# Part of a subtraction stage moved from VectorE to GpSimd, and PSUM copies moved from ScalarE to VectorE

## The chip, the cores and the metric

The kernel runs on one core of one Trainium2 chip. Its time is the device time of one execution in microseconds. What is compared is the kernel before with the kernel after the change, each in several executions on the same chip. Five engines work side by side and meet only at semaphores: TensorE (PE), VectorE (DVE), ScalarE (ACT), GpSimd (POOL) and SyncE (SP), which issues the transfers here.

## What is computed

The kernel is a decoder of twelve sublayers over an x of 4 sequences of 256 tokens, 128 wide, each sublayer followed by a residual sum and a layer norm. The change lies in the seventh, an attention whose logits come from differences between tokens. Of the reference, this is what matters:

```python
disp = (x @ W_disp).reshape(B, T, nh, bd).transpose(0, 2, 1, 3)
disp_win = _windows(disp, delta)                  # delta = 64 tokens back
strain = disp_win - disp[:, :, :, None, :]
bond_act = gelu(strain @ W_strain + rel_emb @ W_pos)
bond_logits = (bond_act @ W_bond)[..., 0]
damage_act = gelu(strain @ W_dmg + b_dmg)
damage = sigmoid((damage_act @ W_dmg_out)[..., 0] + b_dmg_out[0])
logits = bond_logits - 10.0 * damage
```

Then a masked softmax over the 64 offsets weighs the windows of a value projection.

## The kernel before, in words

`peridynamic` (L2959) has three parts. `peridynamic_project` makes `moved`, the two products of the displacement (one for the bond, one for the damage), with 63 columns of zeros ahead of each sequence. `peridynamic_bonds` (L3053) makes the logits and the damage for every offset, and is the only function that the change touches. `peridynamic_gather` takes the softmax and the weighted sum.

The work of `peridynamic_bonds` is cut into 128 units: 2 groups of heads, 4 blocks of 16 offsets each, 16 units in a block. So there are 8 blocks. A unit is one offset for one group of heads, all four sequences and both products (k = 0 bond, k = 1 damage). A block with small offsets needs all 256 tokens, an earlier one fewer, so that a unit has 208, 224, 240 or 256 tokens per sequence: 1664, 1792, 1920 or 2048 elements per partition for both products, in 32 units each, in blocks 0 and 4, 1 and 5, 2 and 6, 3 and 7.

A unit passes through three engines:

- DVE (L3134) subtracts: `strain` = a window of `moved` minus `moved` at the token itself, one `tensor_tensor` with both inputs in SBUF, into a ring of 4 buffers (`RING`). From unit 4 on it waits until the Gelus of the unit four earlier are done (`gelu_ready`).
- ACT (L3157, L3158) takes two Gelus, one for each product with its bias, into a ring of 3 buffers (`ACTS`). It waits for the strain and, from unit 3 on, until PE has summed the unit three earlier (`summed`).
- PE (L3185) does four small matmuls that sum over the features, into four banks of PSUM (`ps`) in which the 16 units of a block gather.

Once a block's 16 units are summed, three steps move its sums on: **take** (ACT, L3168: four copies from the four banks of PSUM to `rows` in SBUF), **turn** (PE, L3196: sixteen transposes of `rows` into `ps_t`, after the take) and **store** (DVE, L3141: four copies of 512 elements from `ps_t` into `logits` and `damage`). PE may begin the next block only after the take, since the banks are reused (L3180).

The order on every engine comes from one list, `plan` (L3064). The steps of block n lie among the units of block n+1: the take after that block's unit 1, the turn after unit 4, the store after unit 7, and for the last block all three at the end. Each engine walks the list and does its own part in that order.

GpSimd does one thing here: it clears `rows` (L3116), and ACT waits for that before its first unit. Code for a share of GpSimd in the subtraction is there: `by_pool(i)` tells whether unit i is GpSimd's; with `POOL_EVERY = 0` none is. A unit of GpSimd's is two instructions, one for each product, since the loop at L3122 runs over k.

Of the kernel before, what the change touches and what calls it, by code (L numbers as in the profile page):

```python
# [23 lines left out]
ACT = mybir.ActivationFunctionType  # L24
# [4 lines left out]
T = 256  # L29
# [3023 lines left out]
def peridynamic_bonds(m, moved, pos, b_dmg, logits, damage):  # L3053


    nc = m.nc
    G, J, PAD, JB = 2, 64, 63, 16
    NB = J // JB
    RING, ACTS = 4, 3
    units = [(g, jb, p, c) for g in range(G) for jb in range(NB) for p in range(4) for c in range(4)]  # L3060
    blocks = [(g, jb) for g in range(G) for jb in range(NB)]
    NU, NK = len(units), len(blocks)

    plan = []  # L3064
    for i in range(NU):
        plan.append(("unit", i))
        n = i // JB - 1
        if n >= 0 and i % JB in (1, 4, 7):
            plan.append(({1: "take", 4: "turn", 7: "store"}[i % JB], n))
    plan += [(kind, NK - 1) for kind in ("take", "turn", "store")]  # L3070

    def first(jb):

        return PAD + 1 - JB - JB * jb

    POOL_EVERY = 0

    def by_pool(i):

        return POOL_EVERY and i % POOL_EVERY == POOL_EVERY - 1  # L3080

    rank = [sum(by_pool(k) == by_pool(i) for k in range(i + 1)) for i in range(NU)]

    with ExitStack() as ctx:
        place = Place(nc, ctx, "bonds")
        out4 = place.sbuf("out4", [P, 2, 4, 32])
        strain = place.sbuf("strain", [P, RING, 2, B, T])
        act_of = place.sbuf("act_of", [P, ACTS, 2, B, T])
        rows = place.sbuf("rows", [P, 4, 2, T])
        ps = place.psum("ps", [P, 4, BANK])  # L3090
        ps_t = place.psum("ps_t", [P, 2 * TB, 4, 2, 2, JB // 4, 8])
        out4_in = place.counter("out4_in")
        strain_dve = place.counter("strain_dve")
        strain_pool = place.counter("strain_pool")
        gelu_ready = place.counter("gelu_ready")
        summed = place.counter("summed")
        rows_taken = place.counter("rows_taken")
        turned = place.counter("turned")
        stored = place.counter("stored")
        cleared = place.counter("cleared")  # L3100
        block = ctx.enter_context(nc.Block())

        def sides(i):

            g, jb, p, c = units[i]
            j, t0 = jb * JB + 4 * c + p, first(jb)
            both = moved[:, g, :, :, :].rearrange("p b k t -> p k b t")
            return strain[:, i % RING, :, :, t0:T], both[:, :, :, j + t0:j + T], both[:, :, :, PAD + t0:PAD + T]

        @block.sync  # L3110
        def _(sp):
            sp.dma_start(out4[:, :, :, :], m.dram["L2_attn_out4"]).then_inc(out4_in.sem, 16)

        @block.gpsimd
        def _(pool):
            pool.memset(rows[:, :, :, :], 0.0).then_inc(cleared.sem, 1)  # L3116
            for i in range(NU):
                if by_pool(i):
                    if i >= RING:
                        pool.wait_ge(gelu_ready.sem, gelu_ready.nth(i - RING + 1))  # L3120
                    out, window, here = sides(i)
                    for k in range(2):  # L3122
                        ins = pool.tensor_tensor(out[:, k], window[:, k], here[:, k], ALU.subtract)
                    ins.then_inc(strain_pool.sem, 1)

        @block.vector
        def _(dve):
            for kind, i in plan:
                if kind == "unit" and not by_pool(i):

                    if i >= RING:
                        dve.wait_ge(gelu_ready.sem, gelu_ready.nth(i - RING + 1))
                    out, window, here = sides(i)
                    dve.tensor_tensor(out, window, here, ALU.subtract).then_inc(strain_dve.sem, 1)  # L3134
                elif kind == "store":
                    g, jb = blocks[i]
                    dve.wait_ge(turned.sem, turned.nth(i + 1))
                    for k, where in enumerate((logits, damage)):
                        for half in range(2):
                            to = where[:, 4 * half:4 * half + 4, jb * JB:(jb + 1) * JB, g * 8:(g + 1) * 8]  # L3140
                            ins = dve.tensor_copy(to.rearrange("p t (c r) h -> p t c r h", c=4), ps_t[:, :, :, k, half, :, :])  # L3141
                    ins.then_inc(stored.sem, 1)

        @block.scalar
        def _(act):
            act.preload_act_table(ACT.Gelu)
            act.wait_ge(cleared.sem, cleared.nth(1))
            for kind, i in plan:
                if kind == "unit":
                    g, jb, p, c = units[i]  # L3150
                    j, t0 = jb * JB + 4 * c + p, first(jb)
                    side = strain_pool if by_pool(i) else strain_dve
                    act.wait_ge(side.sem, side.nth(rank[i]))

                    if i >= ACTS:
                        act.wait_ge(summed.sem, summed.nth(i - ACTS + 1))
                    act.activation(act_of[:, i % ACTS, 0, :, t0:T], strain[:, i % RING, 0, :, t0:T], ACT.Gelu, bias=pos[:, j:j + 1])  # L3157
                    act.activation(act_of[:, i % ACTS, 1, :, t0:T], strain[:, i % RING, 1, :, t0:T], ACT.Gelu, bias=b_dmg[:, :])\  # L3158
                       .then_inc(gelu_ready.sem, 1)
                elif kind == "take":  # L3160
                    g, jb = blocks[i]
                    t0 = first(jb)
                    act.wait_ge(summed.sem, summed.nth((i + 1) * JB))

                    if i >= 1:
                        act.wait_ge(turned.sem, turned.nth(i))
                    for c in range(4):
                        ins = act.activation(rows[:, c, :, t0:T], ps[:, c, 0:2 * (T - t0)].rearrange("p (b t) -> p b t", b=2), ACT.Copy)  # L3168
                    ins.then_inc(rows_taken.sem, 1)

        @block.tensor
        def _(pe):
            pe.wait_ge(out4_in.sem, out4_in.nth(16))
            for kind, i in plan:
                if kind == "unit":
                    g, jb, p, c = units[i]
                    t0 = first(jb)
                    if i % JB == 0 and i:

                        pe.wait_ge(rows_taken.sem, rows_taken.nth(i // JB))  # L3180
                    pe.wait_ge(gelu_ready.sem, gelu_ready.nth(i + 1))
                    for k in range(2):
                        for half in range(2):
                            part = 32 * (2 * k + half)
                            mm = pe.matmul(ps[part:part + 32, c, 0:2 * (T - t0)], out4[:, k, p, :],  # L3185
                                           act_of[:, i % ACTS, k, 2 * half:2 * half + 2, t0:T], start=(p == 0), stop=(p == 3),
                                           skip_group_check=True)
                    mm.then_inc(summed.sem, 1)
                elif kind == "turn":
                    pe.wait_ge(rows_taken.sem, rows_taken.nth(i + 1))  # L3190

                    if i >= 1:
                        pe.wait_ge(stored.sem, stored.nth(i))
                    for t in range(2 * TB):
                        for c in range(4):
                            mm = pe.transpose(ps_t[:, t, c].rearrange("p k f r h -> p (k f r h)"), rows[:, c, t // TB, (t % TB) * P:(t % TB + 1) * P],  # L3196
                                              m.ident[:, :])
                    mm.then_inc(turned.sem, 1)
# [1353 lines left out]
```

## Time and profile before

| what | us |
|---|---|
| median of three executions | 3975.44 (3934.95 to 3984.34) |
| the profiled execution | 3946.92 |
| its span in the profile | 3945.1 |
| the stretch of `peridynamic_bonds` in it | 1727 to 2018, 291 |
| granted TensorE clock over the span | 0.899 |

The profile lists, for one execution, when each instruction began and ended on its engine. The busy share over the whole span (DVE 66%, PE 84%, ACT 50%, GpSimd 32%) is a mean over twelve sublayers with different limits and tells little of one stage; the stretch of the stage has to be asked for by itself. The chain of work that ended last, on the page, holds only pieces of the last layer norm, each at 0% of the span, so that it does not reach back to the stage either. "Idle before" is the time in which an engine did nothing ahead of an instruction, with the instruction that ended the wait.

### The profile page before, as it was taken

Reading aid. Unit: us, or ns where it says so; the run is one execution under the profiler, and the core shown is the slowest. Engines: PE = TensorE matmul, PEld = TensorE weight load, DVE = VectorE, ACT = ScalarE, POOL = GpSimd, SP = SyncE. Lnnn points to the kernel's source line nnn. Section 1 sums busy time; section 2 is a strip of 40 time slices with the busy share of each in tenths; the row PEclk is TensorE's granted clock in tenths of the full one; section 3 lists DMA queues with packets and bytes.
Section 4 is the critical chain, followed back from the end, with each engine's and each line's share of the span. In section 5 each row is a group of like instructions: output and inputs, shape, how many; then the busy total and the mean of one; then the engine's idle time right before and its main releaser. Section 6 shows DMA issues by size and latency. Waiting matters only on the chain. (4 is left out here: it accounts for less than half of the span.)

```text
span 3945.1 us, 96220 instructions
## 1 busy us (share of the span) xinstructions
PE 3330.3 (84%) x40498; PEld 2337.9 (59%) x40498; DVE 2612.1 (66%) x4510; ACT 1963.8 (50%) x3525; POOL 1267.1 (32%) x842
## 2 busy tenths in 40 slices
PE   7566797999999997765649668999999978999996
PEld 4545665777777776721123345666666666577774
DVE  5124385666666666379977777888888856666653
ACT  1122344555555554359961235656665653255552
POOL 1101304555555553410021236665565621000000
PEclk9577888999999999787868889999999999699996
DMA  1021401000000000810000221111111101010000
GB/s 40 6 70 57 153 1 39 1 10 1 10 1 1 1 1 8 271 45 1 1 5 2 62 69 32 51 54 37 53 50 42 27 19 48 4 22 15 11 1 11
DMA packets 88726, 131.40 MB, mean 33 GB/s; under 512 B 18450, under 2 KB 60106, under 8 KB 87532
## 3 DMA queue, kind: packets, MB, share of 16 engines
q1 hardware_dynamic: 85292, 119.03, 10.6%
q8 instruction: 324, 5.31, 0.6%
q0 software_dynamic: 3008, 6.23, 0.4%
q14 instruction: 102, 0.84, 0.1%
HBM read 86.63 MB, written 10.94 MB: 25 GB/s over the span
## 5 line engine op out<-in xcount | busy, mean ns | idle before, releaser
L2773 POOL TENSOR_TENSOR wide_probs<-wide_probs,wide_factor 128x1024 f32<-128x1024 f32 x128 | 239.6, 1893 | 311.1 <-ACT wide_factor L2734 311.1
L175 POOL TENSOR_TENSOR model_Y<-model_Y,model_X 128x512 f32<-128x512 f32 x12 | 15.2, 1268 | 973.0 <-POOLq L66 973.0
L2280 ACT ACTIVATE narrow_probsT<-narrow_ps_t 128x512 f32<-128x512 f32 (+1 forms) x448 | 232.7, 566 | 185.8 <-PE narrow_ps_t L2184 183.7
L2730 ACT ACTIVATE wide_probs<-wide_ps_s,wide_nm 128x1024 f32<-128x1024 f32 (+1 forms) x256 | 237.2, 926 | 172.5 <-DVE wide_nm L2815 152.8
L2184 PE MATMUL narrow_ps_t<-narrow_Q,second_KQ 32*128 32x256 f32 (+1 forms) x1664 | 286.2, 404 | 3.1 <-ACT narrow_probsT L2280 3.1
L2810 DVE TENSOR_REDUCE wide_nm<-wide_ps_s 128x1 f32<-128x1024 f32 x128 | 155.9, 1219 | 193.7 <-PE wide_ps_s L2616 193.7
L3920 POOL TENSOR_TENSOR local_turn<-local_turn 128x1024 f32<-128x1024 f32 x96 | 226.6, 2368 | 160.6 <-DVE local_turn L3978 160.0
L2335 DVE TENSOR_REDUCE narrow_part<-narrow_ps_s 128x1 f32<-128x512 f32 x384 | 235.8, 681 | 63.5 <-PE narrow_ps_s L2167 63.5
L3134 DVE TENSOR_TENSOR bonds_strain<-peri_in_moved 128x1664 f32<-128x1664 f32 (+3 forms) x128 | 257.0, 2083 | 1.0 <-PEq L66 1.0
L3185 PE MATMUL bonds_ps<-bonds_act_of,bonds_out 128*32 128x448 f32 (+3 forms) x1024 | 158.9, 718 | 111.7 <-ACT bonds_act_of L3158 77.8
L2167 PE MATMUL narrow_ps_s<-second_KQ 32*128 32x512 f32 x768 | 250.4, 663 | 2.3 <-ACT second_KQ L2251 1.0
L2628 PE MATMUL wide_ps<-model_ident,wide_probs 128*128 128x128 f32 (+1 forms) x1664 | 239.0, 274 | 10.8 <-DVE wide_probsT L2820 9.1
L2820 DVE COPY wide_probsT<-wide_ps 128x512 f32<-128x512 f32 x256 | 173.6, 686 | 84.9 <-PE wide_ps L2628 84.0
L2184 PEld LDWEIGHTS narrow_ps_t<-narrow_Q,second_KQ 32*128 32x128 f32 (+1 forms) x1664 | 208.1, 183 | 34.8 <-ACT narrow_probsT L2280 21.5
L2616 PE MATMUL wide_ps_s<-wide_KQ 64*128 64x512 f32 (+1 forms) x1024 | 212.3, 531 | 9.9 <-ACT wide_probs L2730 9.0
L2628 PEld LDWEIGHTS wide_ps<-model_ident,wide_probs 128*128 128x128 f32 (+1 forms) x1664 | 193.3, 139 | 42.7 <-DVE wide_probsT L2820 13.6
L3929 POOL TENSOR_TENSOR local_turn<-local_turn,local_ss 128x1024 f32<-128x1024 f32 x96 | 184.1, 1919 | 83.2 <-ACT local_ss L3864 83.2
L2640 PE MATMUL wide_ps<-wide_probsT,wide_V 128*64 128x128 f32 (+1 forms) x3328 | 195.9, 275 | 0.9 <-DVE wide_probsT L2820 0.9
L3801 PE MATMUL local_ps<-e_wqkv,local_xs 128*128 128x512 f32 x384 | 192.6, 626 | 4.7 <-DVE local_xs L3952 4.3
L2640 PEld LDWEIGHTS wide_ps<-wide_probsT,wide_V 128*64 128x64 f32 (+1 forms) x3328 | 180.4, 137 | 5.4 <-DVE wide_probsT L2820 1.1
L3185 PEld LDWEIGHTS bonds_ps<-bonds_act_of,bonds_out 128*32 128x32 f32 x1024 | 25.6, 125 | 240.1 <-ACT bonds_act_of L3158 178.4
L2616 PEld LDWEIGHTS wide_ps_s<-wide_KQ 64*128 64x128 f32 x1024 | 93.4, 187 | 95.1 <-issue 93.3
(643 smaller groups left out, 8399.9 us busy)
## 6 DMA issues: line engine op xcount, KB each, us to landing
moe_w<-in_L_ffn_w SPq DMA_DIRECT2D x62, 512.0 KB, 4.7
local_V<-local_V SPq DMA_DIRECT2D x96, 128.0 KB
e_wqkv<-in_L_ffn_qkv SPq DMA_DIRECT2D x6, 1536.0 KB, 7.1
local_V<-local_V SPq DMA_DIRECT2D x144, 64.0 KB
context_rows<-in_ctx SPq DMA_DIRECT2D x8, 768.0 KB
e_keys<-in_ctx_T SPq DMA_DIRECT2D x6, 800.5 KB, 4.8
e_source<-in_ctx_T SPq DMA_DIRECT2D x4, 800.5 KB, 4.4
second_source<-in_ctx_T SPq DMA_DIRECT2D x4, 800.5 KB, 5.8
```

The source lines that it names most:

```text
L2167: mm = pe.matmul(bank[:, 0:hi - lo], Qh[:, t * P:(t + 1) * P], Kh[:, lo:hi], start=True, stop=True)
L2184: mm = pe.matmul(bank[0:hi - lo, at:at + q1 - q0], KQ_of(s)[part_of(h), lo:hi], Q2[part_of(h), s % RING, q0:q1], start=True, stop=True, sk ...
L2280: act.activation(probsT[0:high, c % PROBS, h, 0:wide], bank[0:high, 0:wide], ACT.Exp).then_inc(t_taken_act.sem, 1)
L2335: dve.tensor_reduce(part[:, s % 2, t, h, piece:piece + 1], bank[:, :], AX.X, ALU.min).then_inc(s_taken.sem, 1)
L2616: mm = pe.matmul(ps_s[h][:, j * BANK:j * BANK + c1 - c0], KQ[rows, s % 2, pair, K + tile * P:K + (tile + 1) * P], KQ[rows, s % 2, pair, c0 ...
L2628: mm = pe.transpose(bank[0:high(c), j * P:(j + 1) * P], probs[:, n % 2, h, c * P:c * P + high(c)], m.ident[:, :])
L2640: mm = pe.matmul(bank[64 * h:64 * h + 64, 0:P], V[0:high(c), s % 2, c, 128 * pair + 64 * h:128 * pair + 64 * h + 64], probsT[0:high(c), n ...
L2730: act.activation(probs[:, n % 2, h, lo:hi], ps_s[h][:, 0:hi - lo], ACT.Exp, bias=nm[:, n % 2, h, 2 * half:2 * half + 1], scale=1.0, accum_ ...
L2773: pool.tensor_tensor(v, v, factor[:, n // 4 % 2, j:j + 1].broadcast_to([P, CUT]), ALU.mult).then_inc(lowered[i].sem, 1)
L3134: dve.tensor_tensor(out, window, here, ALU.subtract).then_inc(strain_dve.sem, 1)
L3801: mm = pe.matmul(slot[:, j, :], xs[:, b, WIN + u * P:WIN + (u + 1) * P], wqkv[:, i, at + j * BANK:at + (j + 1) * BANK], start=True, stop=True)
L3920: pool.tensor_tensor(turn1[:, n % 2, j, :, :], turn1[:, n % 2, j, :, :], turn2[:, j, :, :], ALU.add)
```

## The change

1. `POOL_EVERY` becomes 6: units 5, 11, 17, ..., 125 (21 of the 128) are subtracted by GpSimd, in two instructions each, and no longer by DVE.
2. The take goes from ACT to DVE: four `tensor_copy` in place of four ACT copies, with the same two waits. DVE now waits for the clearing of `rows` before its first instruction, and ACT no longer does.
3. In `plan` the steps of a finished block come later among the units of the next: take after unit 4 in place of 1, turn after 5 in place of 4, store after 8 in place of 7.

```diff
-        if n >= 0 and i % JB in (1, 4, 7):
-            plan.append(({1: "take", 4: "turn", 7: "store"}[i % JB], n))
+        if n >= 0 and i % JB in (4, 5, 8):
+            plan.append(({4: "take", 5: "turn", 8: "store"}[i % JB], n))
...
-    POOL_EVERY = 0
+    POOL_EVERY = 6
...
         def _(dve):
+            dve.wait_ge(cleared.sem, cleared.nth(1))
             for kind, i in plan:
-                if kind == "unit" and not by_pool(i):
+                if kind == "take":
+                    g, jb = blocks[i]
+                    t0 = first(jb)
+                    dve.wait_ge(summed.sem, summed.nth((i + 1) * JB))
+                    if i >= 1:
+                        dve.wait_ge(turned.sem, turned.nth(i))
+                    for c in range(4):
+                        ins = dve.tensor_copy(rows[:, c, :, t0:T], ps[:, c, 0:2 * (T - t0)].rearrange("p (b t) -> p b t", b=2))
+                    ins.then_inc(rows_taken.sem, 1)
+                elif kind == "unit" and not by_pool(i):
...
         def _(act):
             act.preload_act_table(ACT.Gelu)
-            act.wait_ge(cleared.sem, cleared.nth(1))
...
-                elif kind == "take":
-                    g, jb = blocks[i]
-                    t0 = first(jb)
-                    act.wait_ge(summed.sem, summed.nth((i + 1) * JB))
-                    if i >= 1:
-                        act.wait_ge(turned.sem, turned.nth(i))
-                    for c in range(4):
-                        ins = act.activation(rows[:, c, :, t0:T], ps[:, c, 0:2 * (T - t0)].rearrange("p (b t) -> p b t", b=2), ACT.Copy)
-                    ins.then_inc(rows_taken.sem, 1)
```

## Rows read from the trace of the kernel before

**Rows 1.** Busy time of each engine over the span, from the page.
```profile
PE 3330.3 (84%) x40498; PEld 2337.9 (59%) x40498; DVE 2612.1 (66%) x4510; ACT 1963.8 (50%) x3525; POOL 1267.1 (32%) x842
```

**Rows 2.** Windows, the stage: stretch, length, busy us (instructions), granted clock, DMA.
```profile
1727.00:2018.00 291.00, 175.34 (x1152) 41.00 (x1152) 276.26 (x160) 268.85 (x289) 1.80 (x1) 0.80 0.00 1
```

**Rows 3.** Groups by shape in the stage: count, busy us, mean ns, idle before.
```profile
L3134 DVE TENSOR_TENSOR bonds_strain<-peri_in_moved 128x2048 f32<-128x2048 f32 x32 | 70.8, 2283 | 0.0
L3134 DVE TENSOR_TENSOR bonds_strain<-peri_in_moved 128x1920 f32<-128x1920 f32 x32 | 66.5, 2151 | 0.0
L3134 DVE TENSOR_TENSOR bonds_strain<-peri_in_moved 128x1792 f32<-128x1792 f32 x32 | 62.3, 2016 | 0.0
L3134 DVE TENSOR_TENSOR bonds_strain<-peri_in_moved 128x1664 f32<-128x1664 f32 x32 | 57.9, 1883 | 1.0 <-PEq L66 1.0
...
L3141 DVE COPY peri_logits<-bonds_ps_t 128x512 f32<-128x512 f32 x16 | 10.3, 686 | 13.8 <-PE bonds_ps_t L3196 13.8
L3141 DVE COPY peri_damage<-bonds_ps_t 128x512 f32<-128x512 f32 x16 | 10.2, 679 | 0.0
L3168 ACT ACTIVATE bonds_rows<-bonds_ps 128x512 f32<-128x512 f32 x8 | 4.1, 592 | 1.2 <-PE bonds_ps L3185 1.2
L3168 ACT ACTIVATE bonds_rows<-bonds_ps 128x480 f32<-128x480 f32 x8 | 3.9, 562 | 0.0
L3168 ACT ACTIVATE bonds_rows<-bonds_ps 128x448 f32<-128x448 f32 x8 | 3.6, 537 | 0.0
L3168 ACT ACTIVATE bonds_rows<-bonds_ps 128x416 f32<-128x416 f32 x8 | 3.4, 508 | 0.0
L3116 POOL MEMSET bonds_rows<- 128x2048 f32 x1 | 1.8, 1804 | 23.3 <-POOLq L66 23.3
```

**Rows 4.** Waits in the stage: who waited for whom, us, times, longest.
```profile
DVE peri_logits L3141 <- PE bonds_ps_t L3196: 13.8, 8, 9.2
ACT bonds_act_of L3157 <- DVE bonds_strain L3134: 12.7, 8, 1.9
```

**Rows 5.** Groups by shape over the span, POOL and DVE; columns as in rows 3.
```profile
L3920 POOL TENSOR_TENSOR local_turn<-local_turn 128x1024 f32<-128x1024 f32 x96 | 226.6, 2368 | 160.6 <-DVE local_turn L3978 160.0
...
L175 POOL TENSOR_TENSOR model_Y<-model_Y,model_X 128x512 f32<-128x512 f32 x12 | 15.2, 1268 | 973.0 <-POOLq L66 973.0
...
L179 DVE TENSOR_TENSOR model_Y<-model_Y,model_X 128x512 f32<-128x512 f32 x12 | 21.6, 1802 | 9.9 <-PEq L66 9.9
```

**Rows 6.** Timeline, DVE, first sublayer: start, us, engine, line, what, count.
```profile
26.36 0.69 DVE L555 TENSOR_TENSOR proj_sq<-proj_both 128x512 f32<-128x512 f32 x1
```

**Rows 7.** Timeline, DVE and POOL, start of the gather part; columns as in rows 6.
```profile
2022.51 1.23 DVE L3452 SCALAR_TENSOR_TENSOR peri_logits<-peri_logits,peri_mask 128x1024 f32<-128x1024 f32 x1
...
2033.77 1.16 DVE L3447 SCALAR_TENSOR_TENSOR peri_logits<-peri_damage,peri_logits 128x1024 f32<-128x1024 f32 x1
2035.01 3.20 DVE L3452 SCALAR_TENSOR_TENSOR peri_logits<-peri_logits,peri_mask 128x1024 f32<-128x1024 f32 x1
...
2033.93 3.19 POOL L3431 TENSOR_TENSOR peri_logits<-peri_logits,gather_stat 128x1024 f32<-128x1024 f32 x1 [304.50 <-DVE gather_stat L3464]
2037.08 3.34 POOL L3423 TENSOR_TENSOR peri_logits<-peri_damage,peri_logits 128x1024 f32<-128x1024 f32 x1
...
2075.16 2.40 DVE L3492 TENSOR_TENSOR gather_prod<-gather_ps_w,peri_value 128x496 f32<-128x496 f32 x4
...
2075.32 2.36 POOL L3439 TENSOR_TENSOR peri_logits<-peri_logits,gather_stat 128x1024 f32<-128x1024 f32 x1 [15.04 <-DVE gather_stat L3497]
```

**Rows 8.** Timeline, all engines, a block's end in the stage; columns as in rows 6.
```profile
1833.38 1.93 ACT L3168 ACTIVATE bonds_rows<-bonds_ps 128x480 f32<-128x480 f32 x4
...
1842.74 1.97 PE L3196 MATMUL bonds_ps_t<-model_ident,bonds_rows 128*128 128x128 f32 x16
...
1844.74 1.29 DVE L3141 COPY peri_logits<-bonds_ps_t 128x512 f32<-128x512 f32 x2 [0.28 <-PE bonds_ps_t L3196]
```

## The prediction

> **What bounds the kernel now.** The page first: over the span no engine is full [rows 1], and the chain of work ends inside the last layer norm, so neither tells of this stage. The stage by itself, in the view of windows, does: in 291 us DVE is busy 276.3, ACT 268.9, PE 175.3, GpSimd 1.8 [rows 2]. The 14.8 us in which DVE is idle are nearly all its waits for the turn, 13.8 in 8 times [rows 4]; the longest, 9.2, is the tail after the last unit (take, turn, store), so in the run of the units DVE waits only 4.6. The groups by shape show of what it consists: subtractions 57.9 + 62.3 + 66.5 + 70.8 = 257.5 us and stores 20.5 [rows 3]. Divided by 32, a subtraction takes 1.81, 1.95, 2.08 or 2.21 us by shape, 2.01 in the mean. ACT is close behind: without the takes (4.1 + 3.9 + 3.6 + 3.4 = 15.0 [rows 3]) its Gelus fill 253.9 us, 1.98 a unit, and it waits for the strain [rows 4]. So DVE sets the pace, ACT would take over some 20 us lower, and GpSimd is free.
>
> **What the change takes off DVE.** 21 subtractions: units 5 to 125 fall 5, 6, 5 and 5 times on the four shapes, 5 x 1.81 + 6 x 1.95 + 5 x 2.08 + 5 x 2.21 = 42.2 us.
>
> **What it puts on DVE.** 32 copies out of PSUM. The nearest row is the store's, 10.3 / 16 = 0.644 us for 512 elements [rows 3]; the shorter ones by DVE's own (2.21 - 1.81) / 384 = 1.04 ns an element: 0.61, 0.58, 0.54. Eight of each: 19.0 us. What ACT loses, 15.0, is worth nothing while DVE sets the pace. DVE's own work so comes to 42.2 - 19.0 = 23.2 us less. If nothing else happened, that would be the gain.
>
> **What GpSimd's share costs.** Two neighbouring shapes are in the trace: 128x512 with two SBUF inputs takes 1.27 us, 128x1024 takes 2.37 [rows 5]. The line through them is 2.15 ns an element, so that an instruction of 832, 896, 960 or 1024 elements takes 1.96, 2.09, 2.23 or 2.37, and all 42 take 2 x (5 x 1.96 + 6 x 2.09 + 5 x 2.23 + 5 x 2.37) = 90.7 us. As GpSimd's own time that would be hidden: a unit of some 4.3 us, every 12. But these instructions don't run beside DVE's subtractions. In each layer norm both engines start an add of 128x512 at once [rows 5]: GpSimd takes 1.27, DVE 1.80, where DVE takes 0.69 for such an operation alone [rows 6]. 1.80 is 1.27 and the rest of its own: it stood until GpSimd was done. The start of the gather part shows it both ways [rows 7]. DVE's L3447 runs to 2034.93; GpSimd's L3431, begun at 2033.93, ends at 2037.12, 2.19 after DVE was done. DVE's next, L3452, begins at 2035.01 and needs 3.20 in place of 1.23: it ends 1.1 after GpSimd's end. The following L3423 of GpSimd takes 3.34, 1 more than its like. So two operations with two SBUF inputs take turns, each whole. DVE's operations with an input in PSUM don't take part: four of L3492 go through in 2.40, 0.6 each, while GpSimd runs its 2.36 [rows 7].
>
> The subtraction has two SBUF inputs, on both engines. While GpSimd does half a unit, DVE's next subtraction stands. The upper price is the full 90.7 us; the lower takes 2.19 / 2.37 of it, as L3431 needed once DVE let go, 83.9. I take 87, in the middle.
>
> The Trainium skill's page "GPSIMD Engine Reference", section "Elementwise — side-by-side cycle accounting", gives 4497 ns for a two-input operation of 2048 fp32 elements; by it, as an estimate, the 38,912 elements of the 21 units would hold 85 us, and the sum would be 2 us lower than by the rows.
>
> **What of it is covered.** Where a half falls beside a DVE copy out of PSUM or a DVE wait, DVE loses nothing. I work out one block, with 0 at the end of DVE's unit 4, 2.0 us for a unit on DVE or ACT, 2.1 for a half on GpSimd, and 175.3 / 128, about 1.3, for a unit on PE [rows 2]. The take ends at 2.4. Until then PE can't begin the block, and ACT, with three buffers, stands after unit 2. PE sums unit 0 by 3.7; Gelus 3, 4, 5, 6, 7 end at 5.7, 7.7, 9.7, 11.7, 13.7. DVE does units 5 to 8 by 10.4, the last two after the Gelus of 3 and 4, whose buffers they need. The turn follows PE's unit 5, from 11.0, and takes 1.97 [rows 8]: 13.0. Only then can the store begin, and what is queued behind it on DVE, units 9 to 15, waits too: 2.6 us a block, some 2.7 where one of units 5 to 8 is GpSimd's. For 7 blocks 19, against 4.6 now, where the store waits 0.28 in the block shown [rows 8]: 14 us more.
>
> GpSimd may begin unit p at the end of Gelu p - 4. Its units stand at 5 and 11 of a block, at 1, 7 and 13, or at 3, 9 and 15. By the table, one half of unit 7 (three blocks) and both halves of unit 9 (two blocks) fall into the store and the wait ahead of it, one half of unit 5 (two blocks that have a take) beside the take, most of one half of unit 11 (two blocks) beside the store: 3 x 2.1 + 2 x 4.2 + 2 x 2.1 + 2 x 1.7, 22 us. Bounds: at the least one half in every other block, 8; at the most the 35 that the seven takes and stores last.
>
> **The ends.** DVE now waits for the clearing of `rows`, 1.8 us [rows 3], with all its subtractions behind it: 1.8. In the tail the last take costs 2.6 on DVE for 2.1 on ACT: 0.4. Nothing else is queued on GpSimd until the gather part; no transfer is moved.
>
> **The sum.** -23.2 + 87 - 22 + 14 + 2.2 = +58 us. The profiled execution's 3946.9 so become 4005. That execution lies 28.5 below the median shown and 13.5 below the mean of the four times shown (3934.95, 3946.92, 3975.44, 3984.34). I add the 13.5: 4018. The bounds: with 83.9, 35 covered and no further wait +28; with 90.7, 8 covered and 20 of waits +82.
>
> **Rivals.**
> *GpSimd starves.* In rows 7 DVE had a pause between its two operations. In this stage subtractions follow one another, and GpSimd may get its turn only when DVE has none ready. Then, from the end of GpSimd's unit at 0: Gelus end at 2.0, 4.0, 5.9, 7.9; DVE does its next two by 6.0 and is out of buffers until 7.9; GpSimd gets its first half in at 6.0 to 8.1; three subtractions follow to 14.1; only then comes the second half, 16.2. Six units take 16.2 us in place of 6 x 2.01 = 12.1: 21 x 4.1 = 87 more. The copies and waits, 39.5 + 19 where they were 25, hide in part in the 1.9 x 21 = 40 in which DVE stands anyway: +18 - 25. With the ends +82: 4029, and with the 13.5 4042. For it: no row shows GpSimd waiting behind DVE operations without a pause. Against: in rows 7 the engine that asked got its turn at the next end, both ways. It decides from +79.5 on, 2% of the median, so from 21 x 4.0 a cycle: this rival ends beyond 2% about as often as not.
> The Trainium skill's page "SBUF — State Buffer", section "Who interferes with whom", says that whichever of the two issues first holds the shared ports for its whole instruction; by that, GpSimd's half, issued while DVE is busy, comes ahead of DVE's next, and this rival falls away.
>
> *The windows are dear for GpSimd.* Its rows read whole tiles; here it reads four pieces of 208 to 256 elements at a shifting offset. The point at which it decides: 87 x 1.25 = 108 brings the sum to +80. At 1.35 it is +88: 4035, or 4049.
>
> *The two don't exclude each other here,* because the shapes differ from those of rows 5 and 7. Then DVE loses 23.2, and ACT sets the pace: 253.9, plus 7 x 1.7 at the block starts (Gelu 2 ends at 2.0, PE sums unit 0 at 3.7), some 266, with 2 at the start and 12 at the end 280 in place of 291: -11, 3936, or 3950. Against: all twelve layer norms, and every pair in rows 7.
>
> **How the numbers follow.** Forecast 0.68, GpSimd starves 0.17, dear windows 0.08, no exclusion 0.07. The time is that of the first: 4018. Its own range, and that of the first two rivals, is +28 to +82 on 3946.9, and the runs shown lie from 12 below to 37 above the profiled one: 3963 to 4066. About 2% is what a measurement of this kernel can tell from no change. Slower by more comes from half of the starving case, half of the dear windows and 0.04 of the forecast's upper end: 0.17. Faster by more than 2% would need more than DVE's whole relief: 0.01. Within: 0.82.
>
> **What would show it.** L3134's remaining 107 instances some 0.6 us longer in the mean, with single ones near 4.1, as each absorbs a half of GpSimd's; 42 GpSimd instances of 2 to 4.4 us; the takes at 0.54 to 0.65 on DVE, not lengthened; DVE's wait for the turn near 2.7 a block; ACT's wait for the strain, 12.7 now, several times as long; the stage near 349 us in place of 291. Starving shows as first and second halves of a unit three subtractions apart. If L3134 keeps its 1.9 to 2.3 us, the exclusion was wrong here, and with it the forecast.

## The result, and the profile after

The changed kernel takes 3995.93 us (median of 14 executions, 3984.48 to 4002.1) where the kernel before, on the same chip in the same session, takes 3945.53 (14 executions): a ratio of 1.0118, 95% interval 1.0094 to 1.0141. By the ratio that is 47 us slower (the medians lie 50 apart): less than the 2% that the prediction speaks of, and 3995.93 lies inside its range of 3963 to 4066. The two profiled executions differ by 49.1 us (span 3994.2 for 3945.1).

The stage can be measured by the first subtraction's and the last Gelu's start, as the view of one tile gives them (minimum, median and maximum of the duration in ns, then first and last start). The kernel before had them at 1727.7 (DVE) and 2007.1 (ACT L3158), 279.4 us apart. After:

```profile
L3168 ACT ACTIVATE bonds_act_of<-bonds_strain,e_b_dmg x128: 972/1056/1148, 1734.6 to 2062.2; 128x832 f32<-128x832 f32 x32, 128x896 f32<-128x896 f32 x32, 128x960 f32<-128x960 f32 x32, 128x1024 f32<-128x1024 f32 x32
L3145 DVE TENSOR_TENSOR bonds_strain<-peri_in_moved x107: 1875/2153/4469, 1731.8 to 2058.9; 128x1664 f32<-128x1664 f32 x27, 128x1920 f32<-128x1920 f32 x27, 128x2048 f32<-128x2048 f32 x27, 128x1792 f32<-128x1792 f32 x26
L3123 POOL TENSOR_TENSOR bonds_strain<-peri_in_moved x42: 1675/3606/4411, 1737.5 to 2052.4; 128x896 f32<-128x896 f32 x12, 128x832 f32<-128x832 f32 x10, 128x960 f32<-128x960 f32 x10, 128x1024 f32<-128x1024 f32 x10
```

330.4 us: 51 us longer. With its two ends, from the last copy of the projection to the last store, the stage takes 344.2 us for the 291.0 of [rows 2], +53.2; outside it the two profiled executions differ by 4 us the other way, spread over several sublayers, which no run explains. The longest subtraction on DVE is 4.47 us where it was 2.29; GpSimd's halves last from 1.7 to 4.4. The groups by shape (count, busy us, mean ns, idle before) stand against [rows 3]:

```profile
L3145 DVE TENSOR_TENSOR bonds_strain<-peri_in_moved 128x2048 f32<-128x2048 f32 x27 | 76.5, 2887 | 4.2 <-ACT bonds_act_of L3168 4.2
L3145 DVE TENSOR_TENSOR bonds_strain<-peri_in_moved 128x1920 f32<-128x1920 f32 x27 | 68.3, 2583 | 2.1 <-ACT bonds_act_of L3168 2.1
L3145 DVE TENSOR_TENSOR bonds_strain<-peri_in_moved 128x1792 f32<-128x1792 f32 x26 | 65.8, 2585 | 2.0 <-ACT bonds_act_of L3168 1.9
L3145 DVE TENSOR_TENSOR bonds_strain<-peri_in_moved 128x1664 f32<-128x1664 f32 x27 | 63.4, 2413 | 4.6 <-POOL bonds_rows L3116 2.8 <-ACT bonds_act_of L3168 1.9
...
L3138 DVE COPY bonds_rows<-bonds_ps 128x512 f32<-128x512 f32 x8 | 5.0, 679 | 3.4 <-PE bonds_ps L3185 3.4
L3138 DVE COPY bonds_rows<-bonds_ps 128x480 f32<-128x480 f32 x8 | 4.7, 643 | 0.0
L3138 DVE COPY bonds_rows<-bonds_ps 128x448 f32<-128x448 f32 x8 | 4.4, 607 | 0.0
L3138 DVE COPY bonds_rows<-bonds_ps 128x416 f32<-128x416 f32 x8 | 4.1, 575 | 0.0
```

107 subtractions fill 274.0 us. At the pitch of [rows 3] they would fill 215.3 (27 x 2.21 + 27 x 2.08 + 26 x 1.95 + 27 x 1.81), so DVE stood inside them for 58.7 us. The takes cost 18.2, and none is lengthened; seven of the eight, 15.7, lie in the stretch, the last one in the tail. DVE's waits against [rows 4]:

```profile
DVE peri_logits L3152 <- PE bonds_ps_t L3196: 14.5, 7, 2.7
DVE bonds_strain L3145 <- ACT bonds_act_of L3168: 10.0, 5, 2.1
...
DVE bonds_strain L3145 <- POOL bonds_rows L3116: 2.8, 1, 2.8
```

The first two make 24.5 us in the run of the units, where it was 4.6. The sum in the stretch: -42.2 given away, +58.7 stood, +15.7 takes, +19.9 waits: +52.1, of which neighbouring records that overlap a little take back 1 (51.0 measured). To this the ends add 1.8 for the clearing of `rows` and 0.4 in the tail: 53.2.

How a half of GpSimd's and a subtraction get in each other's way can be seen where a block ends (timeline: start, length, engine, line, what):

```profile
1854.10 7.99 POOL L3123 TENSOR_TENSOR bonds_strain<-peri_in_moved 128x1024 f32<-128x1024 f32 x2 [6.65 <-ACT bonds_act_of L3168]
...
1856.12 4.10 DVE L3145 TENSOR_TENSOR bonds_strain<-peri_in_moved 128x2048 f32<-128x2048 f32 x1
1858.03 4.05 POOL L3123 TENSOR_TENSOR bonds_strain<-peri_in_moved 128x1024 f32<-128x1024 f32 x1
1860.14 2.34 DVE L3138 COPY bonds_rows<-bonds_ps 128x480 f32<-128x480 f32 x4
1862.41 2.27 DVE L3145 TENSOR_TENSOR bonds_strain<-peri_in_moved 128x2048 f32<-128x2048 f32 x1
```

The first row holds both halves of one unit, 1854.10 to 1862.09. GpSimd begins its first half while a subtraction runs, gets its turn at about 1856.1, and the second half begins at 1858.03. DVE's next subtraction needs 4.10 in place of 2.2: it stands 1.9 until the first half is done. Then GpSimd's second half, 4.05 long, stands until DVE ends at 1860.2, and runs beside the take, whose four copies take 2.34 as ever. The subtraction behind the take is a plain 2.27.

### The profile page after: what moved, and what is told of

Same layout as the page of the kernel before. It is cut to its first block and busy times, and to the rows that moved or that the text cites. A ratio compares the mean times of both kernels' runs of the same rounds, so it can differ in the third digit from the quotient of the medians.

```text
span 3994.2 us, 96240 instructions
## 1 busy us (share of the span) xinstructions
PE 3330.9 (83%) x40498; PEld 2334.7 (58%) x40498; DVE 2644.2 (66%) x4521; ACT 1948.8 (49%) x3493; POOL 1400.2 (35%) x884
## 5 line engine op out<-in xcount | busy, mean ns | idle before, releaser
L3145 DVE TENSOR_TENSOR bonds_strain<-peri_in_moved 128x1664 f32<-128x1664 f32 (+3 forms) x107 | 273.5, 2617 | 12.8 <-ACT bonds_act_of L3168 10.0
L2335 DVE TENSOR_REDUCE narrow_part<-narrow_ps_s 128x1 f32<-128x512 f32 x384 | 235.8, 681 | 62.9 <-PE narrow_ps_s L2167 62.9
L3929 POOL TENSOR_TENSOR local_turn<-local_turn,local_ss 128x1024 f32<-128x1024 f32 x96 | 184.3, 1920 | 83.4 <-ACT local_ss L3864 83.4
L3123 POOL TENSOR_TENSOR bonds_strain<-peri_in_moved 128x896 f32<-128x896 f32 (+3 forms) x42 | 131.9, 3161 | 193.1 <-ACT bonds_act_of L3168 193.1
```

Of the source, the lines that this page charges most:

```text
L2335: dve.tensor_reduce(part[:, s % 2, t, h, piece:piece + 1], bank[:, :], AX.X, ALU.min).then_inc(s_taken.sem, 1)
```

## The experiments

The theory: a half of GpSimd's unit and a DVE operation with two SBUF inputs exclude each other, so the share on GpSimd costs what its uncovered halves hold, less the subtractions given away; the takes on DVE and their later place cost the rest. The rivals: the late takes are the whole cost, or GpSimd's share is. All ratios are to the kernel before, with the 95% interval; "the stretch" is first subtraction to last Gelu, 279.4 before and 330.4 after.

### One part alone: the share

```diff
 kernel before
-    POOL_EVERY = 0
+    POOL_EVERY = 6
```

> GpSimd takes every sixth unit; the takes stay on ScalarE and the order of the steps as before. If a half of a GpSimd unit holds up VectorE's next subtraction (the theory): the 42 halves hold some 75 us by the changed kernel's own uncovered halves (1.65 to 1.9 us each), of which only some 8 fall beside the stores and waits, less 42 for the 21 subtractions given away: +20 to +30 us against before, ratio 1.005 to 1.008, and the subtractions on VectorE again at up to 4.4 us. If the share were free and the later takes the whole cost (rival): VectorE has 42 us less to do, ScalarE is the bound with some 269 us, -10 us or more, ratio 0.996 or lower.

Measured: 1.0042 (1.0018 to 1.0067). The stretch is 303.1 us, +23.7. The subtractions fill 278.2, so DVE stood 62.9, less 42.2 given away +20.7; its waits for the turn in the run of the units are 7.9 for 4.6. Two of the four shapes:

```profile
L3134 DVE TENSOR_TENSOR bonds_strain<-peri_in_moved 128x2048 f32<-128x2048 f32 x27 | 79.2, 3001 | 0.0
...
L3134 DVE TENSOR_TENSOR bonds_strain<-peri_in_moved 128x1664 f32<-128x1664 f32 x27 | 61.9, 2361 | 1.0 <-PEq L66 1.0
```

The share by itself makes the kernel slower. The rival that puts all on the takes is out. The ratio fell a little short of what was expected (its interval reaches into it); the trace's 24 us lie within it.

### The other part alone: the takes and their place

```diff
 kernel after
-    POOL_EVERY = 6
+    POOL_EVERY = 0
```

> The takes on VectorE in the later order, no unit on GpSimd. By the theory the share of GpSimd and the takes add up: VectorE has the takes, 18 us, the waits for the turn and for free buffers, 20 us more than before, and the later start, 2 us: +30 to +40 us against before, ratio 1.008 to 1.010, subtractions at 1.9 to 2.3 us as before. If the share of GpSimd is nearly the whole cost (rival): the takes alone add their 18 us and little else, ratio 1.005 or lower.

Measured: 1.0067 (1.0042 to 1.0092). The stretch is 309.5 us, +30.1: takes 18.3, and a wait for the turn in each block. The subtractions are as before (71.0 us for the 32 largest). The timeline of DVE shows the wait, the same 2.68 in all seven blocks:

```profile
1779.49 1.29 DVE L3152 COPY peri_logits<-bonds_ps_t 128x512 f32<-128x512 f32 x2 [2.68 <-PE bonds_ps_t L3196]
...
1860.79 1.29 DVE L3152 COPY peri_logits<-bonds_ps_t 128x512 f32<-128x512 f32 x2 [2.68 <-PE bonds_ps_t L3196]
```

The two parts alone add to +54 in the stretch and 1.0109, next to 51 and 1.0118 together: two costs that add. By the stretch the larger is the takes'; the intervals of the two ratios overlap. The part of the takes again has two pieces: 15.8 us for the seven copies in the stretch and 14.2 of waits for the turn (18.8 for 4.6). The takes on DVE at their old place in the order were not run.

### The share without its reads

```diff
 kernel after
                     for k in range(2):
-                        ins = pool.tensor_tensor(out[:, k], window[:, k], here[:, k], ALU.subtract)
+                        for again in range(3):
+                            if again:
+                                pool.drain()
+                            ins = pool.memset(out[:, k], 0.5)
```

> The changed kernel with one edit: GpSimd fills its units' buffers with a constant, three times with a drain between, in place of subtracting, so that it is busy about as long for a unit and waits and signals the same, but reads no SBUF. The strain of these 21 units is so not computed. If it is GpSimd's reads that exclude VectorE's two-input subtraction (the theory): the subtractions are back at 1.9 to 2.3 us, the 59 us in which they stood go, the waits stay: -40 to -59 us against the changed kernel, about level with before, ratio 0.997 to 1.003. If GpSimd's writes exclude too, or the order of the steps and not the engine pair is at fault (rival): the subtractions stay as long, ratio 1.010 or more.

Measured: 1.0017 (0.9991 to 1.0042), the stretch 281.7 us. GpSimd waits and signals as in the changed kernel, and is busy for some 2.5 us a half, but the subtractions stand no longer:

```profile
L3148 DVE TENSOR_TENSOR bonds_strain<-peri_in_moved 128x2048 f32<-128x2048 f32 x27 | 60.1, 2285 | 4.2 <-ACT bonds_act_of L3171 4.2
L3148 DVE TENSOR_TENSOR bonds_strain<-peri_in_moved 128x1920 f32<-128x1920 f32 x27 | 56.5, 2152 | 2.1 <-ACT bonds_act_of L3171 2.1
L3148 DVE TENSOR_TENSOR bonds_strain<-peri_in_moved 128x1792 f32<-128x1792 f32 x26 | 51.1, 2019 | 3.4 <-ACT bonds_act_of L3171 3.3
L3148 DVE TENSOR_TENSOR bonds_strain<-peri_in_moved 128x1664 f32<-128x1664 f32 x27 | 49.3, 1886 | 5.0 <-POOL bonds_rows L3116 2.8 <-ACT bonds_act_of L3171 2.3
...
L3126 POOL MEMSET bonds_strain<- 128x1024 f32 x30 | 28.3, 952 | 45.6 <-ACT bonds_act_of L3171 43.3
```

The four shapes fill 217.0 us, 1.7 above their old pitch, where it was 58.7. So what makes DVE stand is neither the semaphores nor GpSimd's writes: it is GpSimd's reading of SBUF that DVE's two-input subtraction can't go beside. The Trainium skill's page "SBUF — State Buffer", section "Who interferes with whom", says just this, that such an operation contends with a GpSimd instruction that reads SBUF and not with one that only writes it; the trace agrees, 1.7 us against 58.7.

The section on the chip says that the engines meet only at semaphores; here these two meet without one. One rival is left: in the stage both engines read the same tile, `moved`. The kernel before has a case without a shared tile. DVE's L778 takes 0.69 us alone and 1.72 beside GpSimd's L767, which reads `tiles_raw` and `tiles_levels` (view of L778, two instances, then the timeline):

```profile
L778 DVE TENSOR_TENSOR tiles_invT<-tiles_invT,tiles_ident x2: 692/1206/1720, 110.9 to 118.5; 128x512 f32<-128x512 f32 x2
...
117.20 2.50 POOL L767 TENSOR_TENSOR tiles_A_s<-tiles_raw,tiles_levels 128x512 f32<-128x512 f32 x2 [6.39 <-ACT tiles_raw L750]
118.53 1.72 DVE L778 TENSOR_TENSOR tiles_invT<-tiles_invT,tiles_ident 128x512 f32<-128x512 f32 x1
```

So the two exclude each other without a shared tile as well.

### Twice the share

```diff
 kernel after
-    POOL_EVERY = 6
+    POOL_EVERY = 3
```

> The changed kernel with every third unit on GpSimd, 42 units in place of 21. By the theory, 84 halves of 1.65 to 1.9 us stand against 42 subtractions of 2.0 saved: each further unit costs some 3.6 of hold for 2.0 saved, less what falls beside takes, stores and waits, 21 x 1.6 = 33 less up to 20: +10 to +35 us on the changed kernel, ratio 1.015 to 1.021. If GpSimd's share were a relief and the takes the cost (rival): VectorE loses another 42 us of work, ratio below the changed kernel's 1.012.

Measured: 1.0137 (1.0086 to 1.0188), the stretch 338.3 us, 8 more than with every sixth. The 86 subtractions fill 276.3 us for 173.0 at their old pitch: DVE stands 103.3 us. The stall grows by 45 while the work falls by another 42. So doubling the share neither pays nor costs much more. What was expected, +10 to +35, was a little too dear: at some 1.8 us each the 84 halves would hold 150 us, an estimate, of which 47 were covered, where 16 or 17 of 75 were covered with every sixth unit.

### An earlier take

```diff
 kernel after
-        if n >= 0 and i % JB in (4, 5, 8):
-            plan.append(({4: "take", 5: "turn", 8: "store"}[i % JB], n))
+        if n >= 0 and i % JB in (2, 4, 8):
+            plan.append(({2: "take", 4: "turn", 8: "store"}[i % JB], n))
```

> The changed kernel with the take after unit 2 in place of 4 and the turn after unit 4 in place of 5; the store stays after 8. If the waits of VectorE (14.5 us for the turn in seven blocks, 10 us for free buffers) come from the late take, as the step worked out says, they shrink to some 5 us, and some halves of GpSimd lose their cover: -10 to -20 us against the changed kernel, ratio 1.007 to 1.010. If they come from the slow subtractions (rival), the order changes nothing: ratio 1.011 to 1.013.

Measured: 1.0059 (1.003 to 1.0087), the stretch 310.2 us, 20 below the changed kernel's. DVE's wait for the turn is down to one, in the tail, and its wait for free buffers is gone; ACT's wait for PE falls from 40.4 us to 3.9 (the first line is the changed kernel's, the other two are this run's):

```profile
ACT bonds_act_of L3167 <- PE bonds_ps L3185: 40.4, 6, 8.4
...
ACT bonds_act_of L3167 <- PE bonds_ps L3185: 3.9, 2, 2.0
DVE peri_logits L3152 <- PE bonds_ps_t L3196: 3.6, 1, 3.6
```

DVE stands 63.4 us in its subtractions, 4.7 more, as waits that covered halves are gone. The waits were the order's doing, and cost the changed kernel some 20 us.

### The share only where it is covered

```diff
 kernel after
     def by_pool(i):
-        return POOL_EVERY and i % POOL_EVERY == POOL_EVERY - 1
+        return i >= JB and i % JB == 9
```

> The changed kernel, but GpSimd takes unit 9 of each block from the second on (7 units in place of 21), whose two halves should fall into VectorE's wait for the turn and its store, as they did in two blocks of the changed kernel. If the cost is only the holding up of VectorE's two-input operations (the theory), these 7 units are a relief: 7 x 2.0 = 14 us less than with the takes alone, which was 1.0067, ratio 1.002 to 1.004, and nearly no subtraction above 2.3 us. If each unit on GpSimd costs what the 21 did on average, 51 - 30 = 21 us in all, 1 us a unit (rival): +7 us on the takes alone, ratio 1.0085.

Measured: 1.0034 (1.0003 to 1.0065), the stretch 295.2 us: 14.3 less than with the takes alone, 7 units x 2.0 (the intervals of the two ratios overlap, so that this rests on the traces). No subtraction is above 2.3 us, and GpSimd's halves are undisturbed:

```profile
L3145 DVE TENSOR_TENSOR bonds_strain<-peri_in_moved x121: 1878/2027/2293, 1740.3 to 2032.2; 128x1664 f32<-128x1664 f32 x31, 128x1792 f32<-128x1792 f32 x30, 128x1920 f32<-128x1920 f32 x30, 128x2048 f32<-128x2048 f32 x30
L3123 POOL TENSOR_TENSOR bonds_strain<-peri_in_moved x14: 1676/1886/2177, 1788.6 to 2017.9; 128x896 f32<-128x896 f32 x4, 128x960 f32<-128x960 f32 x4, 128x1024 f32<-128x1024 f32 x4, 128x832 f32<-128x832 f32 x2
```

The same work on the same engine is a relief of 2.0 us a unit where both halves lie beside a wait and a store, and a loss where they don't. But what covers them is a wait that the kernel before did not have, so that this is no version to keep.

### A second tile for GpSimd

```diff
 kernel after
+                        t0 = first(units[i][1])
-                        ins = pool.tensor_tensor(out[:, k], window[:, k], here[:, k], ALU.subtract)
+                        ins = pool.tensor_tensor(out[:, k], window[:, k], value[:, :, PAD + t0:PAD + T], ALU.subtract)
```

> The changed kernel with the second input of GpSimd's subtractions read from the tile of the value projection, of the same shape and strides, in place of the displacement's own; the strain of the 21 units is so not the wanted one. It asks why a half of a unit took 1.65 to 1.9 us where the forecast had 1.96 to 2.37 from operations on two different tiles. If reading both inputs out of one tile is the reason, uncovered halves of 1024 elements take about 2.3 us here and those of 832 about 1.95, and the stage grows by some 10 us. If not (rival), they stay at 1.65 to 1.9 and the stage at about 344 us.

One execution: 3992.58 us, the stretch 329.1, the whole stage 341.2. Neither expectation came out. Halves beside a pause are dearer than with one tile (two of 896 elements in 3.91 us for 3.50, two of 960 in 4.22 for 3.84):

```profile
1823.41 4.22 POOL L3124 TENSOR_TENSOR bonds_strain<-peri_in_moved,peri_value 128x960 f32<-128x960 f32 x2 [12.26 <-ACT bonds_act_of L3169]
...
1948.56 3.91 POOL L3124 TENSOR_TENSOR bonds_strain<-peri_in_moved,peri_value 128x896 f32<-128x896 f32 x2 [11.57 <-ACT bonds_act_of L3169]
```

But the subtractions stand 52.8 us, less than before and not more. The single subtractions that stood tell why. In the changed kernel a half's price depends on its unit. Where a subtraction stood for a whole half, it grew by 1.45 to 1.8 us, by shape, beside units 5, 7, 9 and 11 of a block, and by 1.75 to 2.2 beside units 1, 3, 13 and 15, for the same number of elements; the kernel with the share alone shows the same. A block takes its offsets in rounds of four (0, 4, 8, 12, then 1, 5, ...), so that the offsets of units 4 to 11 leave 1 or 2 when divided by 4, and the others 0 or 3. With the second tile this is gone: 1.62, 1.74, 1.86 and 1.98 by shape at every offset. One subtraction of 1920 elements of each kind, which needs 2.15 alone, in the changed kernel (beside unit 15, then unit 5) and here:

```profile
1841.15 4.20 DVE L3145 TENSOR_TENSOR bonds_strain<-peri_in_moved 128x1920 f32<-128x1920 f32 x1
1980.20 3.83 DVE L3145 TENSOR_TENSOR bonds_strain<-peri_in_moved 128x1920 f32<-128x1920 f32 x1
...
1837.01 4.02 DVE L3146 TENSOR_TENSOR bonds_strain<-peri_in_moved 128x1920 f32<-128x1920 f32 x1
1975.27 4.00 DVE L3146 TENSOR_TENSOR bonds_strain<-peri_in_moved 128x1920 f32<-128x1920 f32 x1
```

All 42 halves so hold about 75 us with one tile and with two. That DVE stands less here is mostly a matter of who came first: beside unit 7, in three blocks, the first half now ends 0.1 us after DVE's next subtraction was ready, so that DVE goes ahead, and the second half falls into the wait for the turn. In the changed kernel the second half began just before, and DVE stood:

```profile
1782.31 3.57 DVE L3145 TENSOR_TENSOR bonds_strain<-peri_in_moved 128x1792 f32<-128x1792 f32 x1 [1.91 <-ACT bonds_act_of L3168]
...
1778.82 2.02 DVE L3146 TENSOR_TENSOR bonds_strain<-peri_in_moved 128x1792 f32<-128x1792 f32 x1 [1.90 <-ACT bonds_act_of L3169]
```

That is 4.5 of the 5.9 us that DVE stands less, and the wait for the turn grew by as much, so that the stretch stayed. Why the offset matters within one tile isn't shown.

### A version that beats both

If DVE sets the pace by some 20 us over ACT, work that needs neither GpSimd nor a second SBUF input can go from DVE to ACT. Half of each store goes, by banks of PSUM, so that no bank is read by both (code shortened):

```diff
 kernel before, on DVE
-   to = where[:, 4 * half:4 * half + 4, ...]
-   ins = dve.tensor_copy(to.rearrange(...), ps_t[:, :, :, k, half, :, :])
+   to = where[:, 4 * half:4 * half + 2, ...]
+   ins = dve.tensor_copy(to.rearrange(...), ps_t[:, 0:2, :, k, half, :, :])
 and on ACT, as a step "store" after its unit 7
+   act.wait_ge(turned.sem, turned.nth(i + 1))
+   ins = act.activation(to.rearrange(...), ps_t[:, 2:4, :, k, half, :, :], ACT.Copy)
+   ins.then_inc(stored_act.sem, 1)
 and on PE, ahead of the next turn
+   pe.wait_ge(stored_act.sem, stored_act.nth(i))
```

> The kernel before, with half of every store (the banks of the last two token tiles) on ScalarE in place of VectorE; nothing on GpSimd. VectorE sets the pace and ScalarE waits for it: a store of 2.4 us on VectorE becomes 1.3, ScalarE gets 1.4 a block, within what it waits now: 7 x 1.1 = 8 us less and 1 in the tail, ratio 0.997 to 0.999. If ScalarE were the bound (rival), 8 x 1.4 = 11 us more, ratio 1.003.

Measured: 0.9978 (0.9949 to 1.0007), the stretch 271.9 us, 7.5 less. As the interval just held 1, it ran once more.

> The kernel with half of every store on ScalarE a second time, since 0.9978 with an interval of 0.9949 to 1.0007 left it open. Its stretch from the first subtraction to the last Gelu was 271.9 us against 279.4: 7.5 us, 0.19% of the time. If that is the gain, the ratio is 0.997 to 0.999; if the trace's 7.5 us are given back later (rival), 1.000.

Measured: 3930.74 us, 0.9945 (0.9912 to 0.9977): faster than the kernel before, by a little. 0.9945 is more than was expected and more than the trace shows: the stretch is 272.0 us, 7.4 less, or 0.998. The executions of the kernel before spread from 3932.68 to 3984.9 beside this run, so that the size is the traces', and the two ratios show the direction. The halves of the stores in the first of the two runs, by groups:

```profile
L3142 DVE COPY peri_logits<-bonds_ps_t 128x256 f32<-128x256 f32 x16 | 6.0, 419 | 14.6 <-PE bonds_ps_t L3206 14.6
...
L3177 ACT ACTIVATE peri_logits<-bonds_ps_t 128x256 f32<-128x256 f32 x16 | 5.0, 364 | 3.8 <-PE bonds_ps_t L3206 3.8
```

And from its view of waits:

```profile
ACT bonds_act_of L3158 <- DVE bonds_strain L3135: 0.7, 1, 0.7
```

ACT waited 12.7 us for the strain before [rows 4]; 0.7 is left. By this the engines are level, and moving more the same way should gain little; it was not tried.

## Why the prediction was right, and where its terms were off

**DVE sets the pace, and ACT's relief is worth nothing.** Right: with the takes alone on DVE the stage grew by 30.1 us although ACT lost 15. Taking some 1 us a block off DVE and giving it to ACT made the stage 7.5 shorter.

**The exclusion.** Right, and the share without its reads shows that it is this: 58.7 us of standing became 1.7 when GpSimd no longer read SBUF.

**The hold of GpSimd's halves, 87 us.** 12 too dear: about 75. The dearer kind of half held DVE 1.77, 1.90, 2.04 and 2.18 us by shape. That is the forecast's line through [rows 5] less 0.19 each time, so that the lower price of the two, 84, was the right one, and the middle 4 too high. The other 8 are the units 5, 7, 9 and 11, eleven of the 21, which held 1.47 to 1.8: the forecast had one price for all offsets. The second rival, dear windows, was wrong in the other direction: some windows were cheap, none was dearer than forecast.

**The cover, 22 us.** 75 less 58.7 is some 16. The list was right half for half: one of unit 7 in three blocks, both of unit 9 in two, one of unit 5 beside the take and most of one of unit 11 beside the store, in two each; they are all of the cheap kind, and so covered less than 2.1 each. The net, 65 forecast for 58.7 measured, was 6 too much.

**The waits, 14 us more.** 19.9. The block worked out had 2.6 for the wait for the turn, and with the takes alone it was 2.68 in every block: 14.2 more in all, as forecast. What the table missed is the other wait: in the five blocks in which GpSimd has one of units 5 and 7, DVE skips a unit and comes to the ring of buffers early, where it waits 1.9 to 2.1 more for ACT. In the trace ACT in turn stands 40.4 us in all for PE, which stands until the take. The earlier take, which removes both waits, gave 20 us back.

**The takes, 19.0, and the ends, 2.2.** The prices are right: 18.2, and 1.8 for the clearing of `rows` (DVE idle 2.8 ahead of its first subtraction, 1.0 before). But the sum has the last take twice. It lies in the tail, where it replaces ACT's, and is there with its 0.4; the 2.5 us that it has in the 19.0 are too much.

**The total and the level.** +58 was forecast for the stage, and it grew by 53.2 (344.2, where the prediction looked for 349). That this is so near is in part luck: the hold with its cover was 6 too high and the waits 6 too low, and they cancel; the last take counted twice, 1 us on the other takes and 1 of overlap make up the 5 that are left. Outside the stage the profiled executions differ by 4 the other way, so that 49 is seen between them, and 47 by the ratio. The 13.5 us added for the level of the runs were not needed: over 14 executions the median of the kernel before is 3945.53, next to the profiled 3946.92. They are most of what lies between 4018 and 3995.93.

**Starving, and no exclusion.** Both out. A half waited for the end of the running subtraction and no longer (4.05 us, of which 2.1 in waiting, with subtractions following one another), and the subtractions stood.

**The two edits apart.** By the prediction's own terms the share comes to +23 (-42.2 + 87 - 22) and the takes with their waits and the ends to +35 (19 + 14 + 2.2). Alone they measured +24 and +30 in the stretch, the takes +32 with the ends. For the takes that is the forecast without the last take's second count; for the share it is in part luck, as in the old order the halves held less (75 for 87) and had less cover (75 less 62.9, 12, for 22). The less conspicuous edit is the dearer one, though the forecast spent most of its words, and its rivals, on the other.

## What to carry to other kernels

Before work goes from VectorE to GpSimd, ask what VectorE does meanwhile: if both read two inputs out of SBUF, a half of GpSimd's adds its own length to VectorE's queue, here 1.45 to 2.2 us for 1.0 saved, and only what lay beside VectorE's copies out of PSUM or its waits was free. Which engine sets the pace is asked of the stage, not of the span; a step given to that engine costs its length, and its later place in the order can cost as much again. The same question, asked the other way, names what can be given away: a few copies out of PSUM to the engine that waits.

## What the runs showed of the hardware that was not expected

The time for which GpSimd's subtraction held VectorE depended on where its two inputs lay. Both in one tile, the same 960 fp32 elements per partition held it about 1.68 us at window offsets that leave 1 or 2 when divided by 4, and 2.04 at the others; with the second input from another tile 1.86 at every offset. Why isn't settled. And GpSimd came in between two subtractions that followed one another without a pause: its half waited only for the one that was running, and VectorE came in between two halves in the same way where it asked first.
